# A gated attention block with a feed-forward layer: x is added to the weighted heads by a DMA of GpSimd's queue

### What is the reference?

```python
def _xattn(q, k, v, igate_w, igate_b, fgate_w, fgate_b, out_w):
    ...
    D = jnp.exp(log_D - max_log_D)
    C = (q_heads @ k_heads.T) / sqrt(dh) * D
    normalizer = jnp.maximum(jnp.abs(C.sum(-1, keepdims=True)), jnp.exp(-max_log_D))
    h = (C / (normalizer + EPS)) @ v_heads
    hn = (h - mean) / jnp.sqrt(var + LN_EPS) * out_w
    return hn
...
x = x + _xattn(_layernorm(x), ctx, ctx, igate_w, igate_b, fgate_w, fgate_b, out_w)
x = x + _ffn(_layernorm(x), kernel, input_scale, kernel_scale, bias)
```

### Which lines change?

For batches 0 to 12 (`ENDING` is 13) GpSimd no longer adds x. After both tiles have been weighted it issues one DMA from its own queue, which reads the batch of x from HBM and adds it to the residual tile in SBUF. VectorE's statistics and its `finish` wait for that DMA. Batches 13 to 15 keep the additions on the engines, and read x from the ring `x_sb`, where it was loaded for the queries. The second load of x by SyncE is gone. There are three residual tiles for two, and two output tiles for three, with a semaphore each for the stores. ScalarE computes the heads' inverse deviation earlier in its slot, and VectorE centres the first tile ahead of the residual's statistics and the second right behind them.

```diff
-OWN_RING = 3
+OUT_RING = 2
+X1_RING = 3
...
         def residual(queue, eng, b, t):
             queue.wait_ge(*h_scaled[t].of(b))
-            queue.wait_ge(own_in[b.k % OWN_RING], b.count(16, 16, OWN_RING))
-            eng.tensor_tensor(x1_at(b, t), x1_at(b, t), o_sb[:, b.k % OWN_RING, t, :],
+            eng.tensor_tensor(x1_at(b, t), x1_at(b, t), x_sb[:, b.k % X_RING, t, :],
                              ALU.add).then_inc(x1_set[t].sem, 1)
...
+        def added_by_dma(b):
+            return b.k < ENDING
+
+        def whole(b, t):
+            if added_by_dma(b):
+                return x_added[b.k % 2], b.count(16, 16, 2)
+            return x1_set[t].of(b - ENDING)
...
-            def load_own(b):
-                if b.follows(OWN_RING):
-                    sp.wait_ge(stored, b.count(16, 16 - 16 * OWN_RING))
-                sp.dma_start(o_sb[:, b.k % OWN_RING, :, :], rows_of(x, b)).then_inc(own_in[b.k % OWN_RING], 16)
...
                 if ahead(m + 10):
                     x_logs(m + 10)
+                if live(m):
+                    head_rstd(m)
                 if live(m + 2):
                     decay(m + 2, 0)
...
-                if live(m):
-                    head_rstd(m)
...
             def head_centre(b, t):
                 dve.wait_ge(*h_stats[t].of(b))
-                if b.follows(2) and b.k < B - 1:
-                    dve.wait_ge(*out_set[t].of(b - 2))
-                    dve.wait_ge(*z_set.of(b - 2))
+                if b.follows(X1_RING) and b.k < B - 1:
+                    dve.wait_ge(*out_set[t].of(b - X1_RING))
+                    dve.wait_ge(*z_set.of(b - X1_RING))
...
             def mix_stats(b, t):
-                dve.wait_ge(*x1_set[t].of(b))
+                dve.wait_ge(*whole(b, t))
...
             def finish(b, t):
                 dve.wait_ge(*y_summed[t].of(b))
-                dve.wait_ge(*x1_set[t].of(b))
+                dve.wait_ge(*whole(b, t))
+                if t == 0 and b.follows(OUT_RING):
+                    dve.wait_ge(stored[b.k % OUT_RING], b.count(16, 0, OUT_RING))
...
+                if live(m - 4):
+                    finish(m - 4, 1)
+                if live(m - 2):
+                    head_centre(m - 2, 0)
                 if live(m - 3):
                     mix_stats(m - 3, 0)
-                if live(m - 4):
-                    finish(m - 4, 1)
-                if live(m - 3):
                     mix_stats(m - 3, 1)
                     mix_moments(m - 3)
                 if live(m - 2):
-                    head_centre(m - 2, 0)
+                    head_centre(m - 2, 1)
...
-                if live(m - 2):
-                    head_centre(m - 2, 1)
...
+            def add_x(b):
+                pool.wait_ge(*h_scaled[0].of(b))
+                pool.wait_ge(*h_scaled[1].of(b))
+                pool.dma_start(x1[:, b.k % X1_RING, :, :], rows_of(x, b), accum_op=ALU.add).then_inc(x_added[b.k % 2], 16)
+
             def slot(m):
-                if live(m + 7) and m.k + 7 < B - 2:
+                if m.k + 7 == ENDING:
                     residual(pool, pl, m + 7, 1)
...
                     scale_heads(pool, pl, m + 8, 1)
+                if live(m + 8) and added_by_dma(m + 8):
+                    add_x(m + 8)
                 if scans(m + 12):
                     parts_low(m + 12)
                 if live(m + 9):
                     head_var(m + 9)
-                if live(m + 8):
+                if live(m + 8) and not added_by_dma(m + 8):
                     residual(pool, pl, m + 8, 0)
```

More of the change, by code:

```diff
@@ L112, in build_kernel @@
         g_sb = sb("g_sb", [P, 2, T, C, U * W])
-        x1 = sb("x1", [P, 2, T, E])
-        o_sb = sb("o_sb", [P, OWN_RING, T, F])
+        x1 = sb("x1", [P, X1_RING, T, E])
+        o_sb = sb("o_sb", [P, OUT_RING, T, F])
         q_nat = sb("q_nat", [P, T, E])
@@ L218, in x1_at @@
                 return x_sb[:, 0, t, :]
-            return x1[:, b.k % 2, t, :]
+            return x1[:, b.k % X1_RING, t, :]
         def natural(b):
@@ L231, in build_kernel @@
         x_in = [sem(f"x_in{r}") for r in range(X_RING)]
-        own_in = [sem(f"own_in{r}") for r in range(OWN_RING)]
+        x_added = [sem(f"x_added{r}") for r in range(2)]
         c_in = [sem(f"c_in{r}") for r in range(C_RING)]
@@ L235, in build_kernel @@
         first_in = [sem(f"first_in{r}") for r in range(2)]
-        stored = sem("stored")
+        stored = [sem(f"stored{r}") for r in range(OUT_RING)]
         gate_w_in, scales_in = sem("gate_w_in"), sem("scales_in")
@@ L401, in residual, with rows_of @@
             queue.wait_ge(*h_scaled[t].of(b))
-            queue.wait_ge(own_in[b.k % OWN_RING], b.count(16, 16, OWN_RING))
-            eng.tensor_tensor(x1_at(b, t), x1_at(b, t), o_sb[:, b.k % OWN_RING, t, :],
+            eng.tensor_tensor(x1_at(b, t), x1_at(b, t), x_sb[:, b.k % X_RING, t, :],
                              ALU.add).then_inc(x1_set[t].sem, 1)
+        def rows_of(t, b):
+            return t[bass.ds(b.k, 1), :, :, :].rearrange("o p t e -> p (o t) e")
+        def added_by_dma(b):
[4 more added lines that the diff above has]
+            return x1_set[t].of(b - ENDING)
         @block.sync
         def _(sp):
-            def rows_of(t, b):
-                return t[bass.ds(b.k, 1), :, :, :].rearrange("o p t e -> p (o t) e")
             def begin_x(b):
@@ L489, in store @@
                     sp.wait_ge(*out_set[at.stop - 1].of(b))
-                    sp.dma_start(rows_of(out, b)[:, at, :], o_sb[:, b.k % OWN_RING, at, :]).then_inc(stored, 16)
+                    sp.dma_start(rows_of(out, b)[:, at, :], o_sb[:, b.k % OUT_RING, at, :]).then_inc(stored[b.k % OUT_RING], 16)
             begin_x(Batch(0))
@@ L531, in slot @@
                     load_parts(m + 1)
-                if live(m - 1):
-                    load_own(m - 1)
                 if live(m + 7):
@@ L545, in _ @@
             slots(slot)
-            sp.wait_ge(stored, 16 * (B - 1 + T))
+            for last in range(OUT_RING):
+                b = Batch(B - 1 - last)
+                sp.wait_ge(stored[b.k % OUT_RING], b.count(16, 16 if last else 16 * T, OUT_RING))
         @block.tensor
@@ L1293, in finish @@
                 dve.wait_ge(*y_summed[t].of(b))
-                dve.wait_ge(*x1_set[t].of(b))
-                stt(o_sb[:, b.k % OWN_RING, t, :], y_bank(b, t), s_out[:, :], x1_at(b, t), ALU.mult,
+                dve.wait_ge(*whole(b, t))
+                if t == 0 and b.follows(OUT_RING):
+                    dve.wait_ge(stored[b.k % OUT_RING], b.count(16, 0, OUT_RING))
+                stt(o_sb[:, b.k % OUT_RING, t, :], y_bank(b, t), s_out[:, :], x1_at(b, t), ALU.mult,
                     ALU.add).then_inc(out_set[t].sem, 1)
```

### What did one profiled run look like?

How to read it: one execution, slowest core, us unless ns; L and a number is a source line. 1 busy time by engine, 2 the same in 40 slices (tenths; PEclk the granted TensorE clock), 3 DMA queues, 4 the chain that set the end, 5 groups by cost and what they waited for, 6 DMA issues and landing times.

```text
span 279.5 us, 10159 instructions; the slowest of 8 cores (273.3 to 279.5 us)
## 1 busy us (share of the span) xinstructions
PE 214.3 (77%) x3963; PEld 141.7 (51%) x3978; DVE 225.4 (81%) x554; ACT 164.8 (59%) x394; POOL 181.1 (65%) x164
## 2 busy tenths in 40 slices
PE   0069660086598789999979899987999999987385
PEld 0055420042476566667656666755666766654131
DVE  1988613999928789999898989879898999999943
ACT  1068830244077678968887795866656647645150
POOL 8360040299094698687688769759879797779700
PEclk9999997559689999999999999999999999999959
DMA  5998894696216747988858669657466536323013
GB/s 130 296 338 212 254 329 127 168 311 192 72 46 182 206 116 225 287 232 247 261 202 257 188 206 245 202 187 196 141 193 215 175 118 198 108 94 123 2 75 150
DMA packets 19179, 52.48 MB, mean 188 GB/s; under 512 B 3832, under 2 KB 6008, under 8 KB 19128
## 3 DMA queue, kind: packets, MB, share of 16 engines
q1 hardware_dynamic: 19128, 51.79, 60.5%
HBM read 41.72 MB, written 10.06 MB: 185 GB/s over the span
## 4 chain that ended last, share of the span: by engine, by line
PE 45%; DVE 27%; issue 14%; ACT 8%; DMA 4%; POOL 1%; DVEq 1%; SPq 0%; ACTq 0%; POOLq 0%
PE work L685 10%; PE y L734 7%; PE qk L651 5%; DVE bn L1160 4%; PE turn L572 3%; ACT zq L983 2%; PE work L664 2%; PE y L732 2%; DMA x_sb<-in_x 2%; PE work L698 2%; PE y L712 2%; PE turn L585 2%; DVE dec L1194 2%; PE arg L631 2%; DVE o_sb L1295 2%
## 5 line engine op out<-in xcount | busy, mean ns | idle before, releaser
L398 POOL TENSOR_TENSOR x<-x,w_out 128x512 f32<-128x512 f32 x30 | 43.0, 1434 | 2.1
L393 POOL TENSOR_TENSOR x<-x,h_r 128x512 f32<-128x512 f32 x30 | 32.4, 1080 | 18.3 <-DVE x L1245 14.5
L685 PEld LDWEIGHTS work<-c_first,dec 128*64 128x64 f32 x512 | 32.4, 137 | 11.8 <-issue 11.7
L685 PE MATMUL work<-c_first,dec 128*64 128x65 f32 x512 | 36.5, 224 | 2.3 <-DVE carry L1201 1.4
L651 PE MATMUL qk<-qT,kT 64*64 64x128 f32 (+1 forms) x1024 | 29.4, 253 | 10.2 <-DVE dec L1194 10.2
L685 PE MATMUL work<-c_sb,dec 128*64 128x65 f32 x512 | 36.8, 224 | 0.5 <-issue 0.5
L403 POOL TENSOR_TENSOR x<-x,o_sb 128x512 f32<-128x512 f32 x29 | 36.8, 1288 | 0.0
L651 PEld LDWEIGHTS qk<-qT,kT 64*64 64x64 f32 x1024 | 25.1, 136 | 16.3 <-issue 13.3
L837 ACT ACTIVATE dec<-arg 128x384 f32<-128x384 f32 x64 | 30.5, 477 | 4.8 <-PE arg L634 4.8
L685 PEld LDWEIGHTS work<-c_sb,dec 128*64 128x64 f32 x512 | 32.4, 138 | 0.6 <-issue 0.6
L1160 DVE BATCH_NORM_STATS2 bn<-x_sb 128x6 f32<-128x512 f32 x32 | 21.4, 685 | 11.9 <-issue 10.5
(11 more groups left out here) (169 smaller groups left out, 555.4 us busy)
## 6 DMA issues: line engine op xcount, KB each, us to landing
c_sb<-in_ctx SPq DMA_DIRECT2D x16, 520.0 KB, 7.3
x_sb<-in_x SPq DMA_DIRECT2D x16, 512.0 KB, 6.8
kT<-in_keys SPq DMA_DIRECT2D x16, 512.0 KB, 7.8
o_sb<-in_x SPq DMA_DIRECT2D x16, 512.0 KB, 5.4
out<-o_sb SPq DMA_DIRECT2D x15, 512.0 KB, 3.5
c_first<-in_ctx SPq DMA_DIRECT2D x32, 130.0 KB, 5.4
arg_queries<-query_parts SPq DMA_DIRECT2D x16, 144.0 KB
query_parts<-arg_queries SPq DMA_DIRECT2D x2, 576.0 KB
```

The costliest lines, as they stand in the source:

```text
L393: eng.tensor_tensor(h, h, h_r[:, t * NH:(t + 1) * NH].unsqueeze(2).broadcast_to([P, NH, DH]), ALU.mult).then_inc(h_normed[t].sem, 1)
L398: eng.tensor_tensor(h, h, w_out[:, :], ALU.mult).then_inc(h_scaled[t].sem, 1)
L685: last = mm(work_ps[rows, u, c * W:(c + 1) * W], heads_dec[:, slot * Q:(slot + 1) * Q], src, start=True, stop=True)
```

### How fast was the old version?

| | before |
|---|---|
| time, median of 3 runs | 283.54 us (280.29 to 284.63) |
| profiled execution | 281.26 us; span of its slowest core 279.5 us |
| spans of the 8 cores | 273.3 to 279.5 us |
| TensorE busy | 214.3 us, 77% |
| VectorE busy | 225.4 us, 81% |
| ScalarE busy | 164.8 us, 59% |
| GpSimd busy | 181.1 us, 65% |
| DMA, mean | 188 GB/s |
| chain that ended last | PE 45%, DVE 27%, issue 14%, ACT 8%, DMA 4%, POOL 1% |

### Did it help?

New time over old: 1.145, so slower.

The changed kernel takes 323.08 us, median of 4 runs (321.64 to 324.56); the kernel before takes 283.24 us in the same comparison. The ratio is 1.145, with a 95% interval of 1.139 to 1.151: slower by 39.8 us.

What follows compares the result with a forecast made beforehand. TensorE and VectorE were taken to share the limit; 0.3 to 0.7 us off each of 13 batches gave 4 to 9 us, with the DMA mostly in time, so 277 us, a saving of 6.5 us, range 268 to 294 us.

Steps and rivals of the forecast that it cites:

- What bounds the kernel: Mid-kernel, of 20 us: TensorE busy 17.68, VectorE 18.66, sharing the limit; GpSimd, busy 16.11, doesn't end the batch.
- The new order: VectorE, each batch: about 2.7 us of work between the start of the first statistics and the end of the second centring.
- the sum: Batch of 11.5 us: 2.7 us on VectorE, then 1.08 + 1.43 us on GpSimd, leave some 6.3 us for the DMA.
- The DMA's landing: Adding DMA, between GpSimd's last weighting and the statistics: estimated at 5.5 to 7 us, mostly in time; plain load 5.4 us.
- a room of 6.3 us: What remains of an 11.5 us batch for the DMA after VectorE's 2.7 us and GpSimd's 1.08 + 1.43 us.
- What comes off: VectorE's less disturbed centring and short waits for GpSimd's sums: 0.3 to 0.7 us per batch, 4 to 9 us over 13.
- The way to the other side: DMA takes 8 us beside other loads: 13.2 us batches, 22 us more, about 305 us; slower by over 2%: chance 0.25.
- The tiles: Third residual tile and second output tile should cost nothing, as a tile comes free more than a batch ahead.

### Why was the prediction wrong?

The prediction was 277 us with a range to 294; measured were 323.08 us, 39.8 us more than before (283.24). The main cause has two parts that belong together: an adding DMA that lands after 7.2 us within a loop of VectorE's order, and a new order of VectorE's work, made to give it room, which lengthens the path between TensorE's product and its next heads. The new order alone, with x added by GpSimd as before, took 307.58 us against 281.68: 25.9 us. With the new order and the DMA, but with x left out and nothing waiting for the DMA, the kernel took 304.49 us, so the wait adds 18.6 us. With the DMA and the old order it took 337.28 us, and VectorE's statistics waited for all 13 DMAs, 51.1 us in total: the new order did make room, but at a price of its own.

- **What bounds the kernel.** Said: TensorE and VectorE share the limit, GpSimd doesn't end the batch. This held, but the reasoning stopped at the busy shares. The two engines hand over to each other twice per batch: VectorE's last addition waits for the product, TensorE's next heads wait for VectorE's carry. Before, 3.59 us of VectorE's time lay between them, with the new order alone 5.63 us. The other half of the batch stayed (7.84 and 7.97 us).
- **The new order.** Said: it leaves 2.7 us between first statistics and second centring. No term of the sum priced the order itself; this is the step that failed. The sum put the order's cost at nothing, without a reason; alone it measured 25.9 us. It put the first statistics and the second centring onto the path from product to carry, and with the new order alone TensorE's wait for the carry rose from 1.4 to 14.8 us. With the second centring put back behind the carry in that kernel, it took 297.13 us. What the rest holds, 14.5 us, includes the later statistics, ScalarE's earlier deviation and an unfilled wait of VectorE for ScalarE (8.0 us against 1.7 before); no run takes these apart. The traces point to the statistics, which now end later: ScalarE waits for their moments, its next decay stands behind that wait, and TensorE waits for the decay, for 8.5 us with the centring back and 19.2 us in the changed kernel, against 0.3 us before.
- **The DMA's landing.** Said: 5.5 to 7 us, against a room of 6.3 us, mostly in time. Measured: 7.2 us (6.0 to 8.1), late in 8 of the 13 batches for 21.8 us. The estimate sat around the limit, so that "mostly in time" was a coin toss told as the likely case; the sum also left out 0.56 us that GpSimd stands between its last weighting and the issue. A plain copy in its place landed in 5.0 us, and the kernel took 305.17 us: the plain load's 5.4 us, from which the estimate came, was about right for a plain copy, but the adding cost 2.2 us where the estimate left 0.1 to 1.6 us for it. The Trainium skill, page "DMA: Bandwidth & Descriptors", section "Anatomy of one DMA — SWDGE (gpsimd) path", fits a DMA of GpSimd's queue with 2.0 us and its bytes at 436 GB/s; for 524,288 bytes that makes an estimate of 3.2 us. The trace doesn't agree: 5.0 us plain and 7.2 us adding, beside the other loads.
- **What comes off.** Said: 4 to 9 us, by less disturbed centrings and fewer waits for GpSimd. GpSimd's busy time did fall, by 24.9 us (181.1 to 156.2), but there is no gain to be seen: with the same order, the kernel whose DMA nobody waits for took 304.49 us and the one with GpSimd's additions 307.58 us, and their intervals overlap. The centrings grew, from a mean of 811 to 884 ns: in the new order the second one often began beside a GpSimd multiplication and took up to 1.55 us, where most took 0.82 us before.
- **The way to the other side.** Said: a landing of 8 us, 13.2 us per batch, 305 us. A longer batch was there, at 14.3 us, and so was the wait for the DMA. But the 22 us added were too few against 39.8, as they rested on the landing alone; the order was missing here too.
- **The tiles.** Said: three residual and two output tiles cost nothing. No wait for a store shows among VectorE's waits after, and two residual tiles served the kernel without the wait.

### What carries over to other kernels?

Before crediting a reordering with the slack that it gives one consumer, follow the hand-overs between the two busiest engines, and count what the new order puts between "my input from the other engine" and "its input from me": here two moved pieces of about 0.7 and 1.4 us, with a small move on ScalarE, cost 25.9 us over 16 batches. Work that fills a wait is free only in that place. A DMA in place of an engine's instruction frees the engine, but puts its issue and landing into the dependence, here 0.56 us ahead of the issue and 7.2 us from there to the landing, where two additions of 1.29 us had stood; ask first for the length of the loop that it closes, and keep its landing clearly below the room rather than at it.

### What did the runs show of the hardware?

- Adding in the DMA cost time: 512 KB landed in 7.2 us with the addition and 5.0 us as a plain copy, from the same queue in the same place; 256 KB with the addition in 4.8 us. The page of each, DMA issues of the plain copy and of the half:

```profile
x<-in_x POOLq DMA_DIRECT2D x13, 512.0 KB, 5.0
```

```profile
x<-in_x POOLq DMA_DIRECT2D x13, 256.0 KB, 4.8
```

- The adding DMA also held the DMA engines about twice as long for the same bytes. The pages' rows of GpSimd's DMA queue (packets, MB, share of 16 engines' span) for the change and for the plain copy: 12.4% of 321.6 us is 39.9 us on each engine, 3.1 us for each of the 13 DMAs; 6.7% of 303.0 us is 20.3 us, 1.6 us for each.

```profile
q0 software_dynamic: 1872, 6.82, 12.4%
```

```profile
q0 software_dynamic: 1872, 6.82, 6.7%
```

- GpSimd's own time for issuing such a DMA was 0.88 us (0.87 to 1.05), behind a wait of 0.56 us: 1.44 us, against 2 x 1.29 us for the two additions that it replaces. Issuing the plain copy took 0.59 us.
- The centring, 0.68 us by itself, took 1.45 us where it met a GpSimd multiplication, and in the kernel with the new order alone its mean rose to 1199 ns (811 before). The Trainium skill, page "SBUF — State Buffer", section "Who interferes with whom", says that a VectorE instruction with two SBUF inputs contends with a GpSimd instruction that reads SBUF; these rows agree. GpSimd's instruction beside the 1.45 us, which started at 169.35 us:

```profile
169.21 1.04 POOL L1493 TENSOR_TENSOR k_w<-c_sb,facs 128x512 f32<-128x512 f32 x1 [2.92 <-ACT facs L934]
```

- The granted clock fell behind idle stretches of TensorE: before the change, it was 1.00 in the stretch from 140 to 160 us; after, 0.91, and 0.83 from 100 to 120 us, where TensorE was busy for 15.03 of 20 us. 1.00 is the level of 2.4 GHz; the other two are means of stretches that were partly at 1.2 GHz. TensorE's busy time rose by 13.5 us, with the same matmuls to do. In the change, TensorE was busy for none of the 2 us from 102 to 104 us, and from 104 to 108 us the clock was 0.50. The idle time came first, so the lower clock is taken for a consequence of the waits; what it cost wasn't measured apart.
